# Loop bounds for each engine, and the place of one VectorE addition, in a one-core audio tower

## The diff under test

`run` takes the first step of the loop as an argument, and how far ahead of a step the engine's jobs reach. TensorE and ScalarE loop over steps 7 to 31 (six passes), VectorE and GpSimd over 10 to 30 (five passes), SyncE over 6 to 26 (five passes). In VectorE's order the last addition of a tile, `mixed`, moves from behind `pT_low` to a place ahead of it and of `qk_centred`, which does something for tile 0 alone.

```diff
         START = -MAX_AHEAD
         END = tiles - MIN_AHEAD
-        FIRST = RING - MIN_AHEAD
-        LAST = FIRST + (tiles - MAX_AHEAD - FIRST) // RING * RING
 
-        def run(eng, order):
+        def run(eng, order, first, ahead=0):
 
+            last = first + (tiles - ahead - first) // RING * RING
...
-            for j in range(START, FIRST):
+            for j in range(START, first):
                 step(j, j)
-            with eng.Fori(FIRST, LAST - RING + 1, RING) as j:
+            with eng.Fori(first, last - RING + 1, RING) as j:
                 for u in range(RING):
-                    step(j + u, FIRST + u)
-            for j in range(LAST, END):
+                    step(j + u, first + u)
+            for j in range(last, END):
                 step(j, j)
...
-            run(sp, order)
+            run(sp, order, -MIN_AHEAD, MAX_AHEAD)
...
-            run(pool, order)
+            run(pool, order, RING - MIN_AHEAD)
...
-            run(act, order)
+            run(act, order, 1 - MIN_AHEAD)
...
                 at(-4, attn_low)
+                at(-6, mixed)
                 at(0, qk_centred)
                 at(0, pT_low)
-                at(-6, mixed)
                 at(-2, half_sums)
...
-            run(dve, order)
+            run(dve, order, RING - MIN_AHEAD)
...
-            run(pe, order)
+            run(pe, order, 1 - MIN_AHEAD)
```

## The program it belongs to

```python
h = _L0_tok_ref(x, W, b)             # mean of 4 frames, features, linear
h = h + attn(_layernorm(h))          # qkv, rope, q/|q|, k/|k|, softmax, Wo + bo
h = h + ffn(_layernorm(h))           # real(ifft(fft(x) @ w)) + bias
...
q = apply_rope(q); k = apply_rope(k)
q = q / jnp.sqrt(jnp.sum(q * q, axis=-1, keepdims=True) + 1e-06)
attn = jax.nn.softmax(jnp.einsum('bthd,bshd->bhts', q, k) / math.sqrt(HD), axis=-1)
```

## Baseline

| | before |
|---|---|
| time, median of 3 runs | 302.3 us (302.05 to 303.29) |
| profiled execution, its own time | 302.08 us |
| its span in the trace | 300.5 us |
| TensorE matmul busy | 271.6 us (90%) |
| VectorE busy | 230.5 us (77%) |
| GpSimd busy | 186.2 us (62%) |
| ScalarE busy | 182.2 us (61%) |
| chain that ended last: TensorE | 74% |
| chain that ended last: "issue" | 5% |

### Its profile

One profiled execution on the slowest core, in us unless ns is written; L12 is line 12 of the kernel. 1 busy time (PEld: TensorE's weight loads), 2 busy tenths in 40 slices (PEclk: granted clock), 3 DMA queues, 4 the chain that ended last, 5 costly groups with the idle time before them and its releaser, 6 DMA issues.

```text
span 300.5 us, 12279 instructions
## 1 busy us (share of the span) xinstructions
PE 271.6 (90%) x4506; PEld 236.2 (79%) x4506; DVE 230.5 (77%) x715; ACT 182.2 (61%) x456; POOL 186.2 (62%) x235
## 2 busy tenths in 40 slices
PE   7669878999999899999999999999999999998774
PEld 7349756788888778888887898788888888887663
DVE  0544767888888788788888888898888888888664
ACT  2234386766666556776666766666677666666531
POOL 2465246577777656666677766667666667754322
PEclk9978999999999999999999999999999999999998
DMA  7931221022222222222211222222222200000001
GB/s 255 388 117 72 72 74 70 2 86 63 63 79 72 91 89 92 92 87 87 64 54 74 70 87 87 87 87 87 87 87 89 89 19 23 21 17 17 26 20 52
DMA packets 11553, 24.01 MB, mean 80 GB/s; under 512 B 1340, under 2 KB 7038, under 8 KB 11518
## 3 DMA queue, kind: packets, MB, share of 16 engines
q1 hardware_dynamic: 10032, 22.02, 21.2%
q10 hardware_dynamic: 1486, 1.51, 1.5%
HBM read 19.34 MB, written 4.19 MB: 78 GB/s over the span
## 4 chain that ended last, share of the span: by engine, by line
PE 74%; issue 5%; DVE 1%; ACT 1%; ACTq 0%; DVEq 0%
PE banks L672 45%; PE banks L787 10%; PE banks L678 10%; PE banks L775 7%; PE banks L798 2%; DVE h1T_lo L531 0%; ACT q_mask L412 0%; DVE qk_n L592 0%; ACT qk L387 0%; DVE y L631 0%; DVE o_lo L522 0%; ACT h1T_hi L368 0%; ACT o_hi L362 0%; ACT kT L410 0%; DVE g_mv L619 0%
## 5 line engine op out<-in xcount | busy, mean ns | idle before, releaser
L250 POOL TENSOR_TENSOR h_rs<-eps_t,minus_half 128x1 f32<-128x1 f32 x32 | 17.6, 550 | 77.0 <-DVE eps_t L550 77.0
L672 PE MATMUL banks<-w_hi,hT_hi 128*128 128x512 f32 (+1 forms) x128 | 48.9, 382 | 3.1 <-DVE hT_lo L516 2.0
L387 ACT ACTIVATE qk<-banks 128x512 f32<-128x512 f32 x32 | 19.2, 600 | 51.8 <-PE banks L672 51.8
L419 ACT ACTIVATE e<-banks 128x1024 f32<-128x1024 f32 x32 | 32.9, 1028 | 27.0 <-PE banks L775 27.0
L274 POOL TENSOR_TENSOR by_cos<-qk,const 128x512 f32<-128x512 f32 x32 | 41.1, 1285 | 11.9 <-ACT qk L387 10.7
L231 POOL TENSOR_TENSOR pair_sum<-x_in 128x512 f32<-128x512 f32 x32 | 41.6, 1299 | 5.0 <-DMA x_in<-x 4.9
L672 PE MATMUL banks<-w_lo,hT_hi 128*128 128x512 f32 (+1 forms) x128 | 43.5, 340 | 0.0
L672 PE MATMUL banks<-w_hi,hT_lo 128*128 128x512 f32 (+1 forms) x128 | 43.4, 339 | 0.0
L787 PEld LDWEIGHTS banks<-v_one,e 64*64 64x64 f32 x2048 | 33.1, 134 | 6.7 <-issue 6.6
L787 PE MATMUL banks<-v_one,e 64*64 64x17 f32 x2048 | 36.4, 208 | 1.1 <-issue 0.9
L509 DVE TENSOR_TENSOR pT_lo<-banks,pT_hi 128x256 fp32r<-128x256 f32 x32 | 13.6, 425 | 30.3 <-ACT pT_hi L351 30.3
(11 more groups left out here) (89 smaller groups left out, 787.7 us busy)
## 6 DMA issues: line engine op xcount, KB each, us to landing
x_in<-x SPq DMA_DIRECT2D x32, 512.0 KB, 3.3
out<-y SPq DMA_DIRECT2D x32, 128.0 KB, 1.7
w_raw<-w_qkv SPq DMA_DIRECT2D x1, 512.0 KB, 4.3
dft_sb<-dft ACTq DMA_DIRECT2D x1, 384.0 KB, 3.4
w_raw<-w_tok ACTq DMA_DIRECT2D x1, 256.0 KB, 4.5
w_raw<-w_qkv SPq DMA_DIRECT2D x1, 256.0 KB, 5.8
w_freq<-w_re ACTq DMA_DIRECT2D x1, 256.0 KB, 8.3
w_raw<-w_o SPq DMA_DIRECT2D x1, 256.0 KB, 8.7
```

What stands on the lines that cost most here:

```text
L419: nc.scalar.activation(e[:, m % RING].rearrange("p r c a t -> p r (c a t)"), ps_scores.rearrange("p r c a t -> p r (c a t)"), ACT.Exp, sca ...
L672: mm = nc.tensor.matmul(ps, a[:, c, :], w[:, c, first:first + width], start=(c == 0 and k == 0), stop=(c == C - 1 and k == 2))
```

## On the chip

Faster: a run takes 2.6% less time than it did.

| | before | after |
|---|---|---|
| time, median | 302.18 us (301.45 to 303.29) | 294.04 us (293.59 to 295.42) |
| ratio, 95% interval | | 0.9736 (0.9691 to 0.9780) |
| span of the profiled execution | 300.5 us | 292.4 us |
| span up to the query and key product of step 6 | 60.41 us | 61.39 us |
| from there to that of step 32 | 213.51 us | 204.35 us |

A forecast was written before the change was run, and what follows sets the result against it. TensorE was taken to set the pace in the steady steps, idling ahead of most score products. From 302.3 us, 5 came off for the steps and 1.5 went back for the loops: 298.8 us, range 295.8 to 302.6.

The forecast's parts named there:

- Main cause: Steady steps: scores wait 0.24 us for the next tile's sine, delayed by the last addition; moving it ends the sine 0.3 us earlier.
- The gain for one step: Steps with both jobs: about 23 of 26 gain 0.2 to 0.24 us each, 5 us off in sum.
- The first pass I leave as it was: First pass of the loop, 33.98 us, another 1.4 us over a later pass: taken as unchanged by the diff.
- the forecast's own terms: Loops of TensorE and ScalarE: six passes for four, at 0.24 us per pass; two more cost 0.5 us.
- The turns: Loop ends: two more passes cost 0.5 us, five turns without the idle gap 1 us more; 1.5 us given back.
- The counter-case: Engines turning at different steps: about 5 us more, with a gap closing by half 304.5 us; slower overall had chance 0.10.
- The sum: Whole kernel: 302.3 - 5 + 1.5 = 298.8 us; chance 0.72 of faster.

## Looking back

### Why the prediction held in its mechanism and missed in its size

**Main cause: right.** The forecast said that TensorE idled ahead of the score products because VectorE came late to the sine half of the next tile's rotation, held up by the last addition, and that the new place of the addition in VectorE's idle time would remove this. With that move alone the kernel took 296.25 us for 302.55, ratio 0.9787; the 6.1 us of the scores put down to "issue" are gone from its waits. So the place of this one addition is the main cause of the gain: 6.3 us of the 8.1 measured. In the steps whose timelines are shown, the sine ended 4.74 us after the step's first query and key product before the change and 4.36 us after it, 0.38 us earlier where 0.3 was forecast.

**The gain for one step was sized too small.** The forecast took 0.2 to 0.24 us in about 23 steps, 5 us. The straight steps fell from 8.08 to 7.78 us, 0.30 us in each of 26 steps, 7.8 us. This term of the sum failed, and two things had been left out of it. First, the idle time as listed is not all that a wait costs: without a wait the scores begin 0.07 us before the group ahead of them ends (207.81 for 207.88), so that they take 0.62 us on the chain where they had taken 0.24 + 0.70. Second, the list named 23 waits "issue", while all 26 steps that have both jobs ran at the slower pace; they should have been counted by the steps.

**"The first pass I leave as it was": wrong.** That was the second step to fail, a term left at nothing: the forecast let this loss stand, and the change removed it. The first pass of the loop had cost 1.4 us over the next, and step 31, straight code behind the loop, had lost 0.9 us, 0.51 of it in one gap that the forecast did not look at. In the kernel before:

```profile
272.21 0.86 PE banks L787 x49
273.06 0.51 issue
273.57 0.42 PE banks L787 x15
```

Both losses are gone in the changed kernel, and with the new bounds alone, which the forecast's own terms had made 0.5 us slower, the kernel took 300.52 us, ratio 0.9924, 2.0 us faster. The loss of the first pass lay in step 11, in two gaps of TensorE: 0.70 us ahead of the mixing product and 0.43 us among the value products, where nothing is waited for. The second belongs to TensorE's own loop: with that loop alone put back to steps 10 to 30, step 11 took 9.38 us again, 1.19 of them in that gap. With TensorE's earlier code eight matmuls shorter, and its times 3.8 us later, the gap moved to step 12. The first gap did not come back with TensorE's loop alone put back; its cause stays open.

What the stop among the value products is was not settled, but the traces say more than that it comes where TensorE goes through its code for the first time. Five kernels whose TensorE loop begins at step 10 stopped there, and in each a packet of instructions began on the larger of the two instruction queues ahead of the stop: 2.27, 0.83, 1.25, 1.22 and 0.85 us ahead of stops of 0.43, 1.46, 1.19, 1.19 and 1.53 us. The later the packet began, the longer was the stop, and TensorE went on 2.3 to 2.7 us after that beginning each time. This points to the delivery of instructions. It is a reading of times: no run took the delivery away by itself, and the first passes that begin at step 7 drew packets too and show no such stop.

The counts of that queue, before and after, fit as far as they go:

```profile
q8 instruction: 23, 0.38, 0.5%
```

```profile
q8 instruction: 14, 0.23, 0.3%
```

The Trainium skill, page "Runtime: NRT & Kernel Launch", section "Instruction fetch mechanics", states that instructions come in blocks of 16 KiB, and the trace agrees (0.38 MB / 23 = 16.5 KB). The same section of the Trainium skill counsels against branches, since one whose target is outside the two pages held must fetch first. Here the first pass of TensorE's loop drew five packets before the change, more than two, and yet the warm passes drew none (no instruction packet from 130 to 228 us); with the longer loops alone the kernel was 2.0 us faster. So the measurement decides against that rule for this loop.

**The turns: about right.** The forecast let the loops give back 1.5 us. Outside the two stalls, steps 6 to 31 were 1.0 us longer than 26 straight steps before (213.51 - 26 x 8.08 - 2.4), and 2.1 us after (204.35 - 26 x 7.78): 1.0 us given back. The counter-case, that turns at different steps would cost 5 us more, fell (its own terms, 302.3 + 5 - 2.5, make 304.8 rather than 304.5): with all four engines turning together a pass took 31.40 us for 31.49 to 31.54, about 0.11 us for each of five passes.

**The sum.** 7.8 us from the steps and 2.4 from the stalls, less 1.0 for the turns, less 1.0 of a longer begin and 0.1 of a longer end, make the 8.1 of the two spans. The begin goes in the main with the clock. The windows up to step 6, with the granted clock third from the end, of the kernel before, of the changed one, and of the one with TensorE's loop put back:

```profile
0.00:60.41 60.41, 48.79 (x624) 40.48 (x625) 34.56 (x91) 29.89 (x68) 29.61 (x40) 0.94 0.37 131
```

```profile
0.00:61.39 61.39, 50.36 (x624) 41.89 (x625) 34.55 (x91) 29.91 (x68) 29.55 (x40) 0.92 0.38 129
```

```profile
0.00:60.48 60.48, 49.22 (x625) 40.79 (x625) 34.54 (x91) 29.87 (x68) 29.57 (x40) 0.94 0.37 131
```

The last has the change's order and all its bounds but TensorE's, and begins as fast as before where the mean granted clock was 0.94; the longer one ran at 0.92. With ScalarE's loop put back as well, the begin took 61.15 us, at 0.92. But a kernel with all the new bounds (the addition behind the sine) took 60.81 us at 0.94, so up to 0.4 us may be theirs.

**What the forecast did not see.** The scores wait for the addition too, for that of the same step. Placed right behind the sine, it let the sine end early, and yet the step took 8.00 us, with 0.17 us idle put down to the addition. So an early sine alone does not bring the gain: the addition must not come late in its place. The place that the forecast spoke of gives both, but the forecast did not name the second wait.

### What to carry to other kernels

Where an engine that is busy 90% of the time idles for a fraction of a microsecond in every step, look for the other engine's job that ends last ahead of it, and for idle time of that engine into which a job in its way can be moved; then check that the moved job is not awaited by the same product. Size such a wait by the length of whole steps that have it, not by the idle time listed, which leaves out the overlap that a wait breaks. And read the first pass of a loop and the straight steps one by one: a single gap of 0.4 to 1.5 us hides in their mean.

### What was not expected of the hardware

TensorE stopped for 0.43, 1.46, 1.19, 1.19 and 1.53 us inside one burst of 64 small value products, in five traces, without a wait in the code there; in four of them, whose TensorE code is the same up to that point, ahead of the same last ten matmuls, and in the fifth, with shorter code ahead, one step later ahead of the last eleven. Two more such stops, of 0.51 and 0.84 us, stand in straight code behind the loop. After one stop, of 1.46 us, the granted clock fell to 1.2 GHz for 3.4 us, and the next step took 9.30 us; after those of 1.19 and 1.53 us it stayed at 1.00. A loop's turn, once warm, cost 0.26 to 0.28 us for a pass when all engines turned at the same step (31.41 for 31.15 us, and 31.40 for 4 x 7.78).
